# Adding the local sums directly behind the low parts, and pooling with one 256-column product

### Which function is being tuned?

```python
def _fwd(x, ...):
    local = bn(conv2d(x, w_pre), bn_pre)                  # 1x1
    l1, l2, l3 = (bn(conv2d(local[:, part], w, dilation=k), bn_k) ...)   # 3x3, dilations 1, 2, 3
    local = concatenate([l1, l2, l3], axis=1)
    q, k, v = windows(conv2d(x, w_qkv))                   # 8x8 windows, 16 heads of 8
    attn = softmax(q @ k.T * d ** -0.5 + bias)
    out = image(attn @ v)
    ax = avgpool(pad(out), 8, 1, ...)                     # means over 8 rows
    ay = avgpool(pad(out), 1, 8, ...)                     # means over 8 columns
    out = ax + ay + local
    out = conv2d(pad(out), w_dw, pad=3, groups=C)         # depthwise 8x8
    return bn(conv2d(out, w_pw), bn_proj)

x = x + _fwd(group_norm(x), ...)
x = x + conv2d(group_norm(x), quantised_w)                # 3x3
```

### What does the change do?

VectorE's `local_sum` of a stage (with the wait for its products) now comes before the query masks in stage 0, and before the low local values in stage 3. Pooling multiplied the high and then the low attention rows by the same matrix, 128 columns each, both into the first half of the bank. Now one product of 256 columns puts the high ones into the first half and the low ones into the second; `local_sum` adds the halves, as it did.

```diff
-        att_h, att_l = (shared[:, k, :].bitcast(F16).rearrange("p (r a c) -> p r a c", a=4, c=C) for k in range(2))
+        att_hl = shared[:, :, :].rearrange("p k n -> p (k n)").bitcast(F16).rearrange("p (k r a c) -> p k r a c", k=2, a=4, c=C)
+        att_h, att_l = att_hl[:, 0, :, :, :], att_hl[:, 1, :, :, :]
...
                         if next_row and st < 3:
                             low(row + 1, nr, st)
-                        if next_row and st == 0:
-                            masked_queries(row + 1, nr)
-                        if st == 3:
-                            dve.wait_ge(S["loc_hd"], row + 1)
-                            for tile in range(2):
-                                ins = v.scalar_tensor_tensor(out=loc_tile(tile, n)[TOK:128, :],
...
-                            ins.then_inc(S["loc_ld"], 1)
                         if n >= 2 or not start:
                             pair = b * NPAIR + (n - 2) * 4 + st
...
                             local_sum(pair, (n - 2) % NWR, st)
+                        if next_row and st == 0:
+                            masked_queries(row + 1, nr)
+                        if st == 3:
+                            dve.wait_ge(S["loc_hd"], row + 1)
+                            for tile in range(2):
+                                ins = v.scalar_tensor_tensor(out=loc_tile(tile, n)[TOK:128, :],
...
+                            ins.then_inc(S["loc_ld"], 1)
...
                 for k in range(2):
                     for a in range(4):
-                        for t in (att_h, att_l):
-                            ins = mm(local_parts[:, 0, :], pool_s[:, (q * 2 + k) * 4 + a, :], t[:, m + k + q // 2, a, :],
-                                     False, k == 1 and a == 3 and t is att_l)
+                        ins = mm(local_parts, pool_s[:, (q * 2 + k) * 4 + a, :], att_hl[:, :, m + k + q // 2, a, :],
+                                 False, k == 1 and a == 3)
```

More of the change, by code:

```diff
@@ L870, in first @@
                             local_sum(pair, (n - 2) % NWR, st)
+                        if next_row and st == 0:
[4 more added lines that the diff above has]
+                                ins = v.scalar_tensor_tensor(out=loc_tile(tile, n)[TOK:128, :],
+                                                             in0=staging[tile * TOK:(tile + 1) * TOK, :],
+                                                             scalar=t_c[0:TOK, 3 * tile:3 * tile + 1],
+                                                             in1=loc_tile(tile, n)[0:TOK, :],
+                                                             op0=ALU.add, op1=ALU.subtract)
+                            ins.then_inc(S["loc_ld"], 1)
                         if n == 1 and st == 3 and not start:
```

### Where does the old version spend its time?

The page is one execution under the profiler, slowest core; times in us unless marked ns, Lnnn a source line. Parts: engine busy times, 40 slices in busy tenths (PEclk is TensorE's granted clock), DMA queues, the critical chain, the costliest instruction groups (busy, mean ns, idle before and its releaser), DMA issues.

```text
span 2506.8 us, 116715 instructions
## 1 busy us (share of the span) xinstructions
PE 2135.5 (85%) x51595; PEld 1660.6 (66%) x51595; DVE 1582.2 (63%) x3269; ACT 1393.4 (56%) x2305; POOL 1069.6 (43%) x937
## 2 busy tenths in 40 slices
PE   0179998988998898888889988998994999699999
PEld 0057776777777777777777777777774999444444
DVE  2657776776767676777667766776652444466664
ACT  0177776667766777767666776686761334101010
POOL 2445554555555555555445544554552334300000
PEclk9999999999999999999999999999998999899999
DMA  3100001002000100100010001001003999744541
GB/s 72 37 33 4 4 4 75 4 5 75 4 4 5 75 4 4 54 25 4 5 75 4 4 5 75 4 4 41 4 4 100 273 268 267 225 126 140 170 142 59
DMA packets 127539, 155.79 MB, mean 62 GB/s; under 512 B 14506, under 2 KB 114518, under 8 KB 122838
## 3 DMA queue, kind: packets, MB, share of 16 engines
q1 hardware_dynamic: 93270, 131.93, 17.2%
q10 hardware_dynamic: 33792, 16.78, 2.5%
HBM read 94.25 MB, written 53.13 MB: 59 GB/s over the span
## 4 chain that ended last, share of the span: by engine, by line
PE 34%; issue 25%; POOL 23%; DVE 6%; ACT 6%; DMA 4%; SPq 2%; POOLq 0%; ACTq 0%; DVEq 0%
PE ps L983 34%; POOL probs_l L475 13%; POOL shared L488 7%; POOL shared L480 2%; ACT probs_h L593 2%; DMA shared<-in_x 1%; ACT kmh L562 1%; SPq L307 1%; ACT probs L593 1%; ACT v_h L557 1%; DVE v_l L754 1%; DMA out_y<-shared 1%; DMA sum_d<-simg 1%; DMA shared<-band_d 1%; DVE shared L952 1%
## 5 line engine op out<-in xcount | busy, mean ns | idle before, releaser
L475 POOL TENSOR_TENSOR probs_l<-probs,probs_h 128x512 f16<-128x512 f32 x512 | 589.9, 1157 | 712.3 <-ACT probs_h L593 712.1
L593 ACT ACTIVATE probs<-ps,shift 128x512 f32<-128x512 f32 x512 | 352.6, 689 | 455.5 <-PE ps L983 453.1
L983 PEld LDWEIGHTS ps<-wl,shared 128*128 128x128 f16 x9216 | 407.2, 101 | 114.4 <-issue 69.4
L983 PE MATMUL ps<-wl,shared 128*128 128x86 f16 (+1 forms) x9216 | 422.6, 207 | 61.9 <-POOL shared L488 55.5
L769 DVE TENSOR_REDUCE nmx<-ps 128x8 f16<-128x512 f32 x512 | 327.8, 682 | 49.1 <-PE ps L983 48.6
L593 ACT ACTIVATE probs_h<-ps,shift 128x512 f16<-128x512 f32 x512 | 352.7, 689 | 0.0
L983 PE MATMUL ps<-v_h,probs_h 128*128 128x36 f16 x2048 | 184.4, 180 | 104.3 <-DVE simg L798 91.1
L983 PE MATMUL ps<-shared,pool_s 128*128 128x128 f16 x4096 | 270.9, 219 | 0.0
L488 POOL TENSOR_TENSOR shared<-shared,edge_s 128x512 f16<-128x512 f16 x256 | 270.2, 1066 | 0.0
L983 PE MATMUL ps<-shared,w1t 128*128 128x512 f16 x1152 | 259.6, 382 | 4.5 <-DVE shared L952 4.5
L983 PEld LDWEIGHTS ps<-qh,kmh 32*128 32x128 f16 x4096 | 180.7, 93 | 108.7 <-issue 108.7
(11 more groups left out here) (155 smaller groups left out, 4754.5 us busy)
## 6 DMA issues: line engine op xcount, KB each, us to landing
sum_d<-simg SPq DMA_DIRECT2D x8, 2304.0 KB, 8.9
x_s<-in_x SPq DMA_DIRECT2D x8, 2048.0 KB, 13.3
shared<-in_x SPq DMA_DIRECT2D x32, 512.0 KB, 4.0
out_y<-shared SPq DMA_DIRECT2D x32, 512.0 KB, 2.6
shared<-sum_d SPq DMA_DIRECT2D x16, 576.0 KB, 9.2
dw_d<-v_h ACTq DMA_DIRECT2D x32, 256.0 KB, 8.2
dw_d<-v_l ACTq DMA_DIRECT2D x32, 256.0 KB, 8.2
simg<-dw_d SPq DMA_DIRECT2D x4, 2048.0 KB, 9.7
```

Source lines behind the costliest of these rows:

```text
L475: g.tensor_tensor(probs_l[:, u % NPB, :], probs[:, u % NPB, :], probs_h[:, u % NPB, :], ALU.subtract)\
L593: ins = s.activation(t[:, u % NPB, :], ps[:, EXP_BANK + u % 2, :], ACT.Exp, bias=shift[:, 0:1])
L983: return nc.tensor.matmul(o, l, r, start=start, stop=stop, **kw)
```

### How long did it take before?

| what | value |
| --- | --- |
| time, median of 3 | 2508.79 us (2505.28 to 2513.77) |
| profiled execution | 2508.58 us, span 2506.8 us |
| TensorE matmul busy | 2135.5 us, 85% |
| VectorE busy | 1582.2 us, 63% |
| ScalarE busy | 1393.4 us, 56% |
| GpSimd busy | 1069.6 us, 43% |
| mean granted TensorE clock | 0.974 |
| chain that ended last | PE 34%, issue 25%, POOL 23%, DVE 6%, ACT 6% |
| TensorE's waits for the local sum, 1090 to 1096.5 us, and 1116 to 1123 us | 1.0 us once in each (stage 1) |
| the same, 1008 to 1036 us (a row in which the next image is also normalised) | 0.3 us, once |
| the same, 1102.5 to 1110 us (stages 2 and 3) | 0.2 us, once |

### What was predicted before the run?

It took the attention rows to be bound by a loop of waits between engines. An earlier sum (31 us) plus the wide product (4) made 35, taken as 30 after absorption: 2479 us, 80% range 2455 to 2500.

### Faster or slower?

Change in run time: +0.42%.

The changed kernel took 2522.66 us (median of 7), the kernel before on the same chips 2511.12 us: ratio 1.0042, 95% interval 1.0022 to 1.0062. It is slower by 0.4%, where 2479 us had been forecast. Its profiled execution has a span of 2520.1 us at a mean granted TensorE clock of 0.958; before it was 2506.8 us at 0.974.

A forecast was written before the change was run, and what follows sets the result against it.

The forecast's parts named there:

- What bounds the rows: Attention rows: no engine full, waits between engines set the length; TensorE's wait for the local sum about 1.0 us in stage 1.
- What passes on to the row, 0.66 us at most: Attention rows: ScalarE's wait for the keys, 0.66 us each, caps what an earlier stage 0 sum gains per row.
- the 35 that had been summed up: Whole kernel: 31 us from the earlier sum plus 4 us from the wide product; 30 taken, some absorbed by edge-copy wait.
- The step that failed: Sum over 64 attention rows: 0.66 us in half, 0.3 in the others, 31 us, from trace durations with no clock term.
- The wide pooling product, counted as a gain of 4 us: Pooling in 256 stages: 0.86 us instead of 0.89, 0.03 us per stage, about 8 us, half of it counted.
- In stage 3 the move brings nothing: Stage 3: sum ahead of the low local values gains nothing; values land 1.4 us later, still 0.4 us before they are needed.
- The rival that was named: Late low local values delay query projection or edges: 0.6 us more per row, 2545 us; few rows, about 2520; slower 0.04.

### Why was the prediction wrong?

An image has eight attention rows, 0 to 7, of four stages each, and the images 1 to 6 are passes of a loop, which starts over five times. "At half" below means time in which TensorE's granted clock was at the lower of its two levels. The sums by stage are from one profiled execution of each kernel.

**What bounds the rows: right.** The local sum behind the four query masks held TensorE up for about 1.0 us in stage 1, and moving it forward by 1.4 us was to clear that. Measured from the next stage's first matmul, the sum ends after 1.74 us instead of 3.17, and TensorE's waits for it fall from 85 to 20 between 400 and 1800 us.

**What passes on to the row, 0.66 us at most: right in size, not in its reason.** The bound was taken from ScalarE's wait for the keys, and that wait did not shrink (33.9 us before, 37.0 after). At full clock the rows 3, 4 and 7 of an image take 25.91 us instead of 26.51, 0.60 us less. The freed 1.0 us went another way: TensorE's wait for GpSimd's edge copies in stage 2 grew from 1.1 to 1.8 us, and that wait decided what was left. That the size came out right is luck. At full clock the gain over all rows is some 31 us (below), near the 35 that had been summed up.

**The step that failed: the sum had no term for TensorE's clock.** It took the durations of the trace, at a mean clock of 0.97, as given. In the rows 0 and 3 to 7 two waits of about 1 us became a single one of 1.8 us in stage 2, and behind it the clock fell to half in 17 of 47 stages where it had fallen in none. Such a stage takes 9.53 us instead of 7.99, so 17 times 1.54, or 26 us, were lost. The mean clock went from 0.972 to 0.958, which is 212 us at half instead of 141. This is the main cause of the measured outcome, and it was shown directly: 36 extra products in each of these rows, which compute nothing that is used, were put into that wait of the changed kernel. No stage there was at half any more, and the 47 stages took 368.8 us instead of 397.5, 28.7 us less. That kernel took 2474.4 us instead of 2522.7; 15.5 us of the 48 were won elsewhere, where the image loop starts over. The same kind of filling in the kernel before, which has no half-clock time in that stage, left the stage as it was (338.5 against 338.7 us) and won nothing (2519.2 us against 2513.7).

**The wide pooling product, counted as a gain of 4 us: wrong in sign.** Its own saving was nearly right; what it does where the loop starts over had no term. From its start to the next matmul the group takes 0.88 us instead of 0.89, where 0.86 was assumed, and the full-clock row is 0.05 us shorter with the product alone, some 3 us in 64 rows. Yet alone it made the kernel 9 us slower (2521.0 us), and on top of the two moves 21 us (2522.7 against 2501.3 us). Much of this lies in the five stages where the loop over the images starts over: they take 61.6 us with the product alone against 50.7, and 62.2 us in the changed kernel against 50.3 with the moves alone; where the other half of the 21 us lies is not shown. TensorE has a wait of 2.3 to 3 us there in every kernel, which nothing in the profile ends, and with the wide product mostly a second one of up to 1.8 us, and twice the time at half (34 instead of 17 us in all). Twenty unused products per row in the kernel before bring the second wait too (62.6 us), so it is not the product's width as such; what brings it stays open. Without the wide product the change would have been a gain of 0.4%.

**"In stage 3 the move brings nothing": nearly, and it has a price.** The rows hardly wait for the later low local values, as said: at full clock the row takes 26.63 us with this move alone for 26.51. But an image's last copy stands behind them, the image's store starts 0.6 us later, and alone this move cost 6 us (2517.2 us at an unchanged clock of 0.972). The rival that was named, a held-up query projection or late edge copies in each row, did not happen at its size of 0.6 us per row; more of the loss lay in row 2 of the images, which waits for that store (252.4 us in all for 245.8).

**Adding up.** The profiled attention rows of the changed kernel are 14.9 us longer than those before. In that sum about 31 us are gain at full clock (stage 1 gives 50.8 us, other stages 13.1, and the longer wait in stage 2 takes 33). Against it stand 26 us from the clock behind the gathered wait, 11.5 us where the image loop starts over, and 8.6 us in row 2 of the images, which waits for the store of the image before. So the clock took most of the gain, and the two costs at the images' boundaries made it a loss. In the runs, moving the masks alone gave 2495.2 us, both moves 2501.3, with the wide product 2522.7.

### What carries over to other kernels?

When a change removes one of several waits of TensorE in a loop, ask where its time goes: if it joins another wait, the clock can fall there and cost most of what was won, and the mean granted clock and the half-clock time by stage say so at once. Compare also the few places outside the steady loop, such as the start of each pass of an outer loop: an average over rows hides 2 us more in each of five. Compare iterations at full clock with all iterations before judging an order of work. A merged matmul with the same columns saved some 3 us here and still made the kernel 9 us slower, and a block moved "where nobody waits" may stand ahead of the one store per image that somebody waits for.

### What did the runs show that was not expected?

- Work that nobody needs, placed in a wait, made the kernel 48 us faster (2474.4 against 2522.7 us), and 1.5% faster than the kernel before. 28.7 us of it came from the wait that was filled, 15.5 us from the start of the image loop's passes.
- The same wait of 1.84 us is followed by half clock in one image (917.09 us) and by full clock in the next (1146.69 us). The loss is therefore a matter of how often (17 of 47), and the time of single runs moves with the clock: the changed kernel's ranged from 2518.0 us at 0.959 to 2529.0 us at 0.953.
- The query masks take 355 ns each on average behind the sum and 533 ns before it, in the rows below (before, then after). The average hides what happens: of the four masks that start at 1091.39 us, three take 340 to 346 ns and one 1133 ns. That one starts at 1091.65 us, just behind an edge copy of GpSimd (1091.46 to 1092.63 us), and ends at 1092.79 us. At 907.09 us, where GpSimd is idle, all four take 356 or 357 ns. "SBUF — State Buffer" of the Trainium skill (section "SBUF: two separate sides") says that VectorE and GpSimd share a pair of ports as an exclusive lock in some forms of instruction, and the second one waits. The trace fits: one mask waits out the edge copy and the others are not slowed.

```profile
L760 DVE TENSOR_SCALAR qm<-qh,hmask_s 128x512 f16<-128x512 f16 x256 | 121.0, 533 | 0.0
```

```profile
L761 DVE TENSOR_SCALAR qm<-qh,hmask_s 128x512 f16<-128x512 f16 x256 | 73.3, 355 | 0.0
```
